# Distance features as three columns of the message projection, turned by transposes, and distance products in two row groups

### Which function is being tuned?

```python
h = jnp.maximum(_layernorm(x, axis=-1), 0.0)
x = x + _L0_gnn_ref(h, adj, ...)          # attention over the graph, 8 heads
h = jnp.maximum(_layernorm(x, axis=-1), 0.0)
x = x + _L1_gnn_ref(h, adj, ...)

def _L1_gnn_ref(x, mask, ...):             # d = 128
    xc = jnp.transpose(x, (0, 2, 1))
    h = jax.nn.relu(_bn(_conv1d(xc, conv1_w, 0), ...))
    h = _bn(_conv1d(h, conv2_w, 8), ...)   # 17 taps
    x_conv = jnp.transpose(jax.nn.relu(h + xc), (0, 2, 1))
    s = x @ w_se.T + b_se                  # 3 columns
    sq = jnp.sum(s * s, axis=-1)
    dist = sq[:, :, None] + sq[:, None, :] - 2.0 * jnp.einsum('bnd,bmd->bnm', s, s)
    A = jnp.exp(-dist) * mask
    msg = jax.nn.relu(x @ w_msg.T + b_msg)
    x_nmp = jnp.einsum('bnm,bmd->bnd', A, msg)
    x_in = jnp.concatenate([x_conv, x_nmp], axis=-1)
    gi, gh = x_in @ w_ih.T + b_ih, x @ w_hh.T + b_hh
    ...                                    # a GRU cell gives the output
```

### What was edited?

The separate 96-row feature projection goes. `w_msg` gets the three columns of `w_se` beside it, so that the message matmuls give 131 columns with the nodes on the partitions; VectorE adds the biases, forms squares, their sum, and high and low halves as 16 small features per node and side, and copies them to a second group 32 places further. One TensorE transpose a tile turns 128 such columns, and ScalarE copies the result into `dist_l` and `dist_r`. Each distance product then has 16 rows instead of 70: half 0 reads partitions 0 to 15, half 1 partitions 32 to 47. GpSimd clears the feature buffer. The order on TensorE, ScalarE and VectorE is changed to suit, 8 taps instead of 4 put off their low term, and the distance products begin at tap 0 of half 1, with the last pair behind the first message tile.

```diff
+SIDE_ROWS = 4 * S + 4
+SIDE = 32
+MSG_COLS = D + S
+MSG_GROUPS = (((0, 3, 0), (3, 5, 1)), ((5, 8, 2),))
-        LATE_TAPS = 4
+        LATE_TAPS = 8
+        DIST_TAPS = (0, 2, 5, 7, 10, 12, 15)
 # GpSimd, before rstd(1, 0) and before rstd(1, 1)
+            pool.tensor_copy(w_msg_dist[:, 0:D], w_msg)
+            pool.tensor_copy(w_msg_dist[:, D:MSG_COLS], w_dist[:, 0:S]).then_inc(w_msg_dist_ready, 1)
...
+            pool.tensor_scalar(feat[:, :, :], ones[:, 0:T][:, None, :].to_broadcast([P, 4 * SIDE, T]), 0.0, None, ALU.mult)\
+                .then_inc(feat_clear, 1)
...
 # TensorE
+                pe.wait_ge(b_diag_ready, 1)
+                pe.matmul(b_coord_ps, ones[0:S, :], b_dist_diag[:, :], start=True, stop=True).then_inc(bout_product, 1)
             def messages(part):
-                for t in range(*PARTS[part]):
-                    last = pe.matmul(block(msg_ps, t), block(h1_t, t), w_msg, start=True, stop=True)
-                last.then_inc(msg_product, 1)
+                pe.wait_ge(h1_t_ready, part + 1)
+                for a, b, g in MSG_GROUPS[part]:
+                    for t in range(a, b):
+                        last = pe.matmul(msg_banks[g][:, t - a, :], block(h1_t, t), w_msg_dist[:, :], start=True, stop=True)
+                    last.then_inc(msg_product, 1)
-            def project_part(part):
...
-                project(feature_ps, w_dist, part, FEATURES, s_product)
...
+            def first_conv(part):
+                if part == 1:
+                    pe.wait_ge(conv_hi_ready, 1)
+                project(conv1_ps, conv1_w, part, P, conv1_product)
+            def turn_features(part):
+                pe.wait_ge(feat_clear, 2)
+                pe.wait_ge(feat_ready, part + 1)
+                a, b = PARTS[part]
+                for t in range(a, b):
+                    last = pe.transpose(block(turned_ps[part], t - a), feat.bitcast(F32)[:, :, t], ident)
+                last.then_inc(feat_turned, 1)
             def turn_x1():
-                pe.wait_ge(msg_added, 2)
+                pe.wait_ge(dist_ready, 4)
             def distances(m):
...
                 for i in range(2):
-                    last = pe.matmul(half(dist_ps[m % 2], i), block(dist_l, m)[0:DIST_ROWS, :],
-                                     half(dist_r, i)[0:DIST_ROWS, :], start=True, stop=True)
+                    rows = slice(i * SIDE, i * SIDE + SIDE_ROWS)
+                    last = pe.matmul(half(dist_ps[m % 2], i), block(dist_l, m)[rows, :], half(dist_r, i)[rows, :],
+                                     start=True, stop=True)
-            project_part(0)
+            first_conv(0)
+            messages(0)
...
-            convolve(0, {5: [lambda: turn_h1(1)], 9: [lambda: project_part(1)]})
+            convolve(0, {8: [lambda: turn_h1(1)], 10: [lambda: messages(1)], 11: [lambda: turn_features(0), lambda: first_conv(1)],
+                         14: [lambda: turn_features(1)]})
...
-            convolve(1, {2 * m + 2: [lambda m=m: distances(m)] for m in range(T)})
+            convolve(1, {k: [lambda m=m: distances(m)] for m, k in enumerate(DIST_TAPS)})
             for m in range(T):
                 pass_messages(m)
+                if m == 0:
+                    distances(T - 1)
 # ScalarE
-            def dist_features(part):
...
+            def copy_features(part):
+                cols = token_columns(part)
+                act.wait_ge(feat_turned, part + 1)
+                for side, buf in enumerate((dist_l, dist_r)):
+                    copy(buf[0:2 * SIDE, cols], turned_ps[part][side * 2 * SIDE:(side + 1) * 2 * SIDE, 0:cols.stop - cols.start]).then_inc(dist_ready, 1)
...
+            conv_input_hi(0)
             tanh_y(1)
-            conv_input(0)
-            dist_features(0)
+            conv_input_raw(0)
             copy_h1_t(1)
-            conv_input(1)
-            dist_features(1)
-            act.wait_ge(s_read, 2)
-            copy(dist_l[0:DIST_ROWS, :], dist_raw[0][0:DIST_ROWS, :])
-            copy(dist_r[0:DIST_ROWS, :], dist_raw[1][0:DIST_ROWS, :]).then_inc(s_hi_ready, 1)
+            copy_features(0)
+            conv_input_hi(1)
+            conv_input_raw(1)
+            copy_features(1)
...
-                act.activation(kern[m], dist_ps[m % 2], ACT.Exp).then_inc(kern_ready, 1)
+                act.activation(kern[m], dist_ps[m % 2], ACT.Exp, scale=2.0).then_inc(kern_ready, 1)
 # VectorE
+            def features(part):
+                a, b = PARTS[part]
+                n = b - a
+                s = coords[:, :, a:b]
+                twice = s[:, None, :, :].to_broadcast([P, 2, S, n])
+                dve.wait_ge(msg_added, 2 + part)
+                dve.tensor_tensor(squares[:, :, a:b], s, s, ALU.mult).then_inc(squares_ready, 1)
...
+                for high, _ in split:
+                    dve.tensor_copy(high, twice).then_inc(feat_hi_ready, 1)
+                dve.wait_ge(squares_ready, part + 1)
+                dve.tensor_reduce(sq[:, a:b], squares[:, :, a:b].rearrange("p c t -> p t c"), AX.X, ALU.add)\
+                   .then_inc(sq_ready, 1)
+                dve.wait_ge(feat_hi_ready, 3 * part + 2)
+                for high, low in split:
+                    dve.tensor_tensor(low, twice, high.bitcast(F32), ALU.subtract)
...
+                dve.tensor_copy(q_hi, sums).then_inc(feat_hi_ready, 1)
+                dve.wait_ge(feat_hi_ready, 3 * part + 3)
+                dve.tensor_tensor(q_lo, sums, q_hi.bitcast(F32), ALU.subtract).then_inc(feat_lo_ready, 1)
+                dve.wait_ge(feat_lo_ready, part + 1)
+                dve.tensor_copy(feat_copies[:, :, 1, :, a:b], feat_copies[:, :, 0, :, a:b]).then_inc(feat_ready, 1)
-            def split_features():
...
             split_conv_in(0)
             messages(0)
             normalise(1, x1, h1, 1)
+            features(0)
+            messages(1)
+            features(1)
             split_conv_in(1)
-            messages(1)
-            split_features()
+            rectify_messages()
```

More of the change, by code:

```diff
@@ L52 @@
 ROWS_PROD, ROWS_SQ_N, ROWS_SQ_M = (0, 4), (32, 2), (64, 2)
-DIST_ROWS = 64 + 2 * S
 FEATURES = 96
+SIDE_ROWS = 4 * S + 4
+Q_HI, Q_LO = 4 * S + 2, 4 * S + 3
+SIDE = 32
+MSG_COLS = D + S
+MSG_GROUPS = (((0, 3, 0), (3, 5, 1)), ((5, 8, 2),))
 VEC = {}
@@ L101, in build @@
         values += [values2, values3]
-        r_row = [sb(f"r_row{i}", [P, N]) for i in range(R_ROWS)]
+        with nc.sbuf_tensor("r_row0", [P, N], F32) as r_row0:
+            pass
+        feat = sb("feat", [P, 4 * SIDE, T], F32R)
+        r_row = [r_row0, sb("r_row1", [P, N])]
+        w_msg_dist, b_msg_dist = sb("w_msg_dist", [P, MSG_COLS]), sb("b_msg_dist", [P, MSG_COLS])
+        b_dist_diag = sb("b_dist_diag", [S, S])
         kq_sb = sb("kq_sb", [P, T, 2 * H])
@@ L151, in build @@
         kern = [ring[:, m, :] for m in range(T)]
-        msg = ring[:, 8, :].rearrange("p (t d) -> p t d", t=T)
+        msg_dist = ring[:, 12:14, :].rearrange("p k n -> p (k n)")[:, 0:T * MSG_COLS].rearrange("p (t c) -> p t c", t=T)
+        msg, coords = msg_dist[:, :, 0:D], msg_dist[:, :, D:MSG_COLS].rearrange("p t c -> p c t")
+        squares, sq = ring[:, 8, 0:S * T].rearrange("p (c t) -> p c t", c=S), ring[:, 8, S * T:(S + 1) * T]
+        feat_l, feat_r = feat[:, 0:SIDE_ROWS, :], feat[:, 2 * SIDE:2 * SIDE + SIDE_ROWS, :]
+        feat_copies = feat.rearrange("p (s k r) t -> p s k r t", s=2, k=2)[:, :, :, 0:SIDE_ROWS, :]
         kern_hi = [kern_hi_tiles[:, m, :] for m in range(T)]
@@ L156, in build @@
         conv_raw, h1_biased, x1_t = ring[:, 9, :], ring[:, 10, :], ring[:, 11, :]
-        dist_raw = [ring[:, 12, :], ring[:, 13, :]]
         x_conv = ring[:, 14, :]
@@ L195, in build @@
         w_rest_ps, bout_ps = slot_b[:, 0:(H - 2) * D], slot_b[:, (H - 2) * D:(H - 1) * D]
+        b_coord_ps = slot_b[:, (H - 1) * D:(H - 1) * D + S]
         h1_turn_ps = [banks[:, 6:8, :].rearrange("p c n -> p (c n)")[:, 0:5 * P], banks[:, 0, 0:3 * P]]
-        conv1_ps, feature_ps, msg_ps = bank_pair(4), bank_pair(1), bank_pair(6)
+        conv1_ps, turned_ps = bank_pair(4), [bank_pair(1), banks[:, 6, :]]
+        msg_banks = [banks[:, b, 0:3 * MSG_COLS].rearrange("p (k c) -> p k c", k=3) for b in (6, 7, 0)]
         conv2_ps = [banks[:, 3, :], banks[:, 0, :]]
@@ L248, in build @@
         x1_turned, x1_t_ready = sem("x1_turned"), sem("x1_t_ready")
-        s_product, s_read, s_hi_ready, dist_ready = sem("s_product"), sem("s_read"), sem("s_hi_ready"), sem("dist_ready")
+        w_msg_dist_ready, b_diag_ready, b_coord_product = sem("w_msg_dist_ready"), sem("b_diag_ready"), sem("b_coord_product")
+        b_msg_dist_ready, feat_clear = sem("b_msg_dist_ready"), sem("feat_clear")
+        feat_lo_ready = sem("feat_lo_ready")
+        squares_ready, sq_ready, feat_hi_ready, feat_ready = sem("squares_ready"), sem("sq_ready"), sem("feat_hi_ready"), sem("feat_ready")
+        feat_turned, dist_ready = sem("feat_turned"), sem("dist_ready")
```

(98 more changed lines are left out.)

### What did one profiled run look like?

How to read it: one execution, slowest core, us unless ns; L and a number is a source line. 1 busy time by engine, 2 the same in 40 slices (tenths; PEclk the granted TensorE clock), 3 DMA queues, 4 the chain that set the end, 5 groups by cost and what they waited for, 6 DMA issues and landing times.

```text
span 209.1 us, 3686 instructions; the slowest of 8 cores (206.8 to 209.1 us)
## 1 busy us (share of the span) xinstructions
PE 201.7 (96%) x1504; PEld 188.9 (90%) x1504; DVE 164.6 (79%) x312; ACT 71.9 (34%) x146; POOL 11.2 (5%) x19
## 2 busy tenths in 40 slices
PE   8799899999999999999999999999999999999992
PEld 8796799999999999999999999999787888888882
DVE  1516999999999999999999778576542479994575
ACT  2323581400400304330210210010676978862441
POOL 0420000000000000000000000002044000000000
PEclk9969999999999999999999999999999999999999
DMA  6999118602030300204000000000000000000002
GB/s 160 282 315 334 58 37 275 261 9 94 0 103 0 100 3 13 90 0 102 3 0 3 0 0 3 0 0 3 0 0 3 0 2 0 0 0 3 0 0 100
DMA packets 3264, 12.32 MB, mean 59 GB/s; under 512 B 368, under 2 KB 944, under 8 KB 2608
## 3 DMA queue, kind: packets, MB, share of 16 engines
q1 hardware_dynamic: 3024, 11.80, 17.7%
q10 hardware_dynamic: 224, 0.30, 0.4%
HBM read 11.53 MB, written 0.56 MB: 58 GB/s over the span
## 4 chain that ended last, share of the span: by engine, by line
PE 89%; DVE 5%; DMA 3%; issue 1%; ACT 1%; SPq 0%; DVEq 0%
PE banks L481 53%; PE banks L531 11%; PE banks L567 5%; PE banks L585 4%; DMA fc_t<-in_fc_t 3%; DVE ring L905 2%; PE banks L555 2%; PE banks L501 2%; PE banks L413 1%; PE banks L411 1%; PE banks L412 1%; PE banks L392 1%; PE banks L621 1%; PE banks L424 1%; PE banks L506 1%
## 5 line engine op out<-in xcount | busy, mean ns | idle before, releaser
L481 PE MATMUL banks<-values,ring 128*128 128x129 f32 x1024 | 116.3, 275 | 0.5 <-ACT values L659 0.5
L481 PEld LDWEIGHTS banks<-values,ring 128*128 128x128 f32 x1024 | 115.3, 192 | 0.9 <-ACT values L659 0.7
L905 DVE SCALAR_TENSOR_TENSOR ring<-r_row,p_col,adj_t 128x1024 f32<-128x1024 f32 (+3 forms) x88 | 81.9, 986 | 6.3 <-PE banks L481 6.1
L671 ACT ACTIVATE values<-banks,v_col 128x128 f32<-128x128 f32 x48 | 13.0, 381 | 31.2 <-PE banks L413 31.2
L930 DVE SCALAR_TENSOR_TENSOR y<-banks,rden,y 128x128 f32<-128x128 f32 x64 | 17.6, 343 | 0.4
L531 PE MATMUL banks<-conv_hi 128*128 128x512 f32 x34 | 13.8, 405 | 0.0
L531 PE MATMUL banks<-conv_hi,conv_lo 128*128 128x512 f32 x34 | 13.4, 394 | 0.0
L627 ACT ACTIVATE values<-v_col 128x8 f32<-128x8 f32 x8 | 1.4, 212 | 33.4 <-PE banks L413 32.8
L531 PE MATMUL banks<-conv_lo,conv_hi 128*128 128x512 f32 x30 | 11.8, 394 | 0.0
L991 DVE TENSOR_TENSOR ring<-ring,adj_t 128x1024 f32<-128x1024 f32 x8 | 9.8, 1219 | 1.2 <-ACT ring L771 1.2
L1000 DVE TENSOR_TENSOR kern_lo_tiles<-ring,kern_hi_tiles 128x1024 fp32r<-128x1024 f32 x8 | 9.7, 1219 | 0.0
(11 more groups left out here) (187 smaller groups left out, 238.9 us busy)
## 6 DMA issues: line engine op xcount, KB each, us to landing
adj_t<-in_adj_t SPq DMA_DIRECT2D x4, 1024.0 KB, 14.9
r_row<-r_rows SPq DMA_DIRECT2D x7, 512.0 KB, 4.2
layer<-in_raw SPq DMA_DIRECT2D x1, 1472.0 KB, 11.1
fc_t<-in_fc_t SPq DMA_DIRECT2D x1, 512.0 KB, 7.2
fp<-in_fp SPq DMA_DIRECT2D x1, 512.0 KB, 8.0
late<-in_late SPq DMA_DIRECT2D x1, 368.0 KB, 11.5
x_in<-in_x SPq DMA_DIRECT2D x1, 256.0 KB, 3.4
x_in<-in_x ACTq DMA_DIRECT2D x1, 256.0 KB, 3.7
```

What stands on the lines that cost most here:

```text
L481: last = pe.matmul(o_block(j, i), block(scores, first + i), values[h % 4][:, t, :], start=(t == 0 and i % 3 == 0), stop=(t == T - 1), skip ...
L671: act.activation(values[h % 4][:, t, 0:D], slot_b[:, (2 * i + h % 2) * D:(2 * i + h % 2 + 1) * D], ACT.Copy, scale=v_col[:, t, h:h + 1]).t ...
L905: dve.scalar_tensor_tensor(out=ring[:, tile_slot(j, t), cols], in0=r_row[h % R_ROWS][:, cols], scalar=p_col[:, t, h:h + 1], in1=adj_t[:, t ...
```

### How long did it take before?

| what | us |
|---|---|
| median of 3 runs | 209.89 |
| lowest, highest | 209.48, 211.12 |
| profiled execution, its own time | 210.85 |
| span of its slowest core (core 1) | 209.1 |
| spans of the 8 cores | 206.8 to 209.1 |
| TensorE matmul busy in that span | 201.7 (96%) |
| VectorE busy | 164.6 (79%) |
| ScalarE busy | 71.9 (34%) |

### Did it help?

New time over old: 1.011, so slower.

| | kernel before | kernel after |
|---|---|---|
| median of 5 runs each, us | 210.82 | 212.29 |
| ratio after / before | | 1.011, 95% interval 1.0078 to 1.0142 |
| span of the slowest core in the profiled execution, us | 209.1 | 210.2 |
| median span of the cores of each die, us | 207.7, 207.7 | 209.8, 210.0 |

The change makes the kernel slower by 1.1%, about 2.3 us. One of the five executions after, 242.97 us with one die at a lower granted clock, is left out of the ratio. The slowest core of the profiled execution before ran at a granted clock of 0.992 and was the odd one out; the medians of the dies, 2.1 and 2.3 us apart, show the same difference as the ratio.

What follows compares the result with a forecast made beforehand. TensorE was taken to bound the kernel from 147.6 us on. Replacing the feature projection gave -0.55 us and the row groups -0.5, together -1.05, so 208.8 us, expected within 207.0 to 210.6.

Steps and rivals of the forecast that it cites:

- TensorE's own stream decides in layer 1: From 147.6 us on TensorE's starts follow without a gap, so only work taken from or put on its stream counts.
- Dropping the feature projection, less what replaces it, gives 0.55 us: TensorE: projection -1.7 us; message columns under 0.1, eight transposes +0.8, data type changes and bias product +0.3; together -0.55.
- The two row groups run side by side and hide a matmul of 0.23 us: Distance pairs on TensorE: one matmul of about 0.23 us hidden, eight times, -1.8 us.
- I take 0.08 us a change: TensorE goes in and out of the small form 16 times around distance pairs: +1.3 us, estimated from 0.07.
- its way to be wrong, 0.2 us a change: Row-group changes drain the array, weight load bare: 3.2 us spent for 1.8 saved; slower by over 1% had chance 0.10.
- the wait ahead of the x1 transposes: In the slower case, TensorE waits 1 us for the turned features; with the dearer row-group changes, 211.7 us.
- As long as no new wait opens: Condition on counting only TensorE's own stream: the change must open no new wait there; no size given.
- The small bias product within 0.1 us: TensorE: part of a +0.3 us term, with three more fp32/fp32r changes among the taps at about 0.07 each.
- VectorE's chains of small operations have slack: These chains sit behind taps on VectorE, with a microsecond of slack each.
- VectorE does not take over at the end: Last low half done at 187.9 us, 3.1 us before TensorE needs it at 191.06, so VectorE does not bound.

### Why was the prediction wrong?

Forecast were 208.8 us with a range of 207.0 to 210.6, from a kernel then timed at 209.89: no change or a small gain. Measured was a kernel 1.1% slower, 212.29 us. The main cause is that the distance products in two row groups cost TensorE 1.3 us instead of giving 0.5, since going into and out of that form costs 0.2 us each time, and that a clear on GpSimd beside VectorE's normalisation opened a wait of about 1 us for TensorE; with both undone, and the small bias product on all rows, the kernel ran at 1.0012 of the time before (0.9988 to 1.0037).

- **TensorE's own stream decides in layer 1: right.** ScalarE's busy time fell by 6.4 us and the kernel did not gain from it.
- **Dropping the feature projection, less what replaces it, gives 0.55 us: right in size, in part by luck.** With the other causes undone layer 1's stretch on TensorE, from its first matmul to the first of the gates, was 44.18 us against 44.84, a gain of 0.66, from which some 0.22 for the bias product on all 128 rows, ahead of layer 1, is to be taken. The sum held 0.07 us for each change between fp32 and fp32r work, and such a change costs about nothing (two points below). What it did not hold is a wait of some 0.18 us for ScalarE's `conv_hi` at the first tap, which now comes sooner.
- **The two row groups run side by side and hide a matmul of 0.23 us: right.** Both matmuls lie within 0.50 us, and with both in one group a pair was 0.22 us longer.
- **"I take 0.08 us a change": wrong, and this is the first step that failed.** The price of going into or out of the small form was taken from the 0.07 us by which the record of a tap behind fp32 transposes is longer. That is a duration, not a step. In the kernel before, the eight transposes of `x1` start 0.11 us apart and the taps 0.23. From the first transpose to the second tap behind them it is 166.11 - 165.00 = 1.11 us, which is 8 x 0.11 + 0.23: the change of data type costs nothing. Going to a product of 16 rows and back is another thing: the weight loads of the pair, and of the matmul behind it, start only as the work before them ends (at 179.99, where that work ends at 180.06). With both products of 16 rows in one row group, so that they cannot run side by side, a pair's steps, from the matmul ahead of it to the second one behind, are 1.31 us against 0.92 in the kernel before, so 0.2 us a change. Sixteen changes cost 3.1 us, and the pairs side by side save 1.8. With products of 96 rows in place of 16, which keep the form of their neighbours, layer 1's stretch fell by 1.27 us and the ratio to the kernel before from 1.011 to 1.0042. The Trainium skill, TensorEngine Tiling (Array Packing), section Key Properties, says that changing the tiling mode drains TensorE; the late weight loads agree, and the price in this kernel is the 0.2 us. What the prediction named as its way to be wrong, 0.2 us a change, is what happened, without the wait ahead of the x1 transposes that it put beside it; that the 211.7 us it gave for this comes near the measured time is luck, as the wait that did open was another.
- **"As long as no new wait opens": it opened, and this is the second step that failed.** The prediction followed TensorE, ScalarE and VectorE, and gave GpSimd's new work no place in time. The clear of 128 x 1024 started at 143.00 us, right behind the reciprocal roots that release VectorE's normalisation, so the two ran together. The normalisation took 2.82 us instead of 1.37, and TensorE stood idle for 0.85 us by the profile. With the clear moved ahead, beside the score tiles, the normalisation took 1.37, the stretch up to layer 1 was 1.07 us shorter, and the ratio was 1.0061. The Trainium skill, SBUF — State Buffer, section SBUF: two separate sides, says that VectorE's two-port operations and GpSimd share a pair of ports as an exclusive lock, and that the loser blocks for the whole instruction. The trace agrees that they collide and that one is held, but not for the whole instruction: of the five VectorE instructions the first, begun 0.05 us behind the clear of 2.79 us, took 1.07 us instead of 0.34, the next three went through inside the clear at 0.33 to 0.34, and the last was held for 1.06 us, until 0.08 us behind the clear's end.
- **The small bias product within 0.1 us: too low.** With 3 rows it is two more borders: 0.62 us from the start of the two matmuls ahead of it to the start of the one behind it, where without it that is 0.22; with 128 rows it was 0.37.
- **VectorE's chains of small operations have slack: right.** TensorE never waited for the features that it turns, though the squares of the second part took 1.31 us instead of 0.18 beside GpSimd's subtraction for `h1`.
- **VectorE does not take over at the end: right, from a misread row.** The low half that is done at 187.9 us is the last but one. The last follows it, so that the slack ahead of TensorE's use at 191.06 was 1.9 us in the kernel before (187.91 + 1.23 = 189.14), not 3.1. In the kernel after it is done at 188.56, and TensorE takes up the last tile at 192.09 without a wait.

### What carries over to other kernels?

Price a small-row matmul by its neighbours: two in two row groups hide one matmul, and each border to full-array work costs about 0.2 us, so at 512 columns a lone pair loses 0.17 us. Only a longer run of small products between two borders could pay; by an estimate from these numbers two pairs in a row would about break even (0.44 us saved for 0.39), and no run tried it. Where a product has few rows and stands alone in a full-array stream, fill it with zero rows to the form of its neighbours; products of 70 and of 96 rows cost the same steps as each other here (0.92 and 0.94 us a pair). Price a change in a stream by the steps from start to start on both sides of it, and not by the longer duration of one record. When work is moved to an idle engine, place it in time as well: look which instruction it releases first, and whether that one suffers beside it.

### What did the hardware show that was not expected?

- GpSimd's clear (2.79 us) held two of five VectorE tensor_scalars on SBUF, the first and the last, for about 0.72 us each, and let the three in between through at full speed. It left scalar_tensor_tensor with two SBUF inputs as it was (1.87 us for three, 1.86 without it). What lets go in the middle of the clear stays open. GpSimd's subtraction of two SBUF tensors held a VectorE tensor_tensor of 9 elements for 1.31 us, to the subtraction's end.
- A TensorE product of 3 rows and 3 columns in fp32 adds 0.40 us between full-array matmuls, the same with all 128 rows 0.14.
- A change between fp32 and fp32r matmuls of the same full form costs about nothing from start to start, though the first matmul's record is 0.07 us longer.
